# Squares and cubic of a recurrent scan in a PSUM bank of their own, router logits in the coupling bank

## What was changed

The squares (sq) and the cubic are no longer tensors in SBUF but two halves of one PSUM bank. The logits give up their bank and take the columns of the coupling bank that lie behind the coupling. In a chunk with both scan and expert layer, TensorE now makes the logits in stage 0 ahead of the coupling products, once q_new is written, and in stage 1 its coupling waits until VectorE has read them. VectorE reads them (copy and maximum) as the first thing of stage 1; these two links leave the table, and so their load of 90 each.

```diff
--- before.py
+++ after.py
@@ -103,8 +103,6 @@
         th = sb("th", [P, NH, B])
         th_hi = sb("th_hi", [P, NH, B], F16)
         th_lo = sb("th_lo", [P, NH, B], F16)
-        sq = sb("sq", [P, NH, B])
-        cubic = sb("cubic", [P, NH, B])
         base = sb("base", [P, NH, B])
         p_raw = sb("p_raw", [P, NH, B])
         p_now = sb("p_now", [P, NH, B])
@@ -157,7 +155,10 @@
         ps_up = [pb(f"ps_up{i}", [P, GC]) for i in range(3)]
         ps_out = pb("ps_out", [P, 2 * H])
         ps_scan = pb("ps_scan", [P, GC])
-        ps_logit = pb("ps_logit", [P, GC])[:, 0:E]
+        ps_logit = ps_scan[:, SW:SW + E]
+        ps_cube = pb("ps_cube", [P, GC])
+        sq = ps_cube[:, 0:SW].rearrange("p (n b) -> p n b", n=NH)
+        cubic = ps_cube[:, SW:2 * SW].rearrange("p (n b) -> p n b", n=NH)
         ps_coupled = ps_scan[:, 0:SW].rearrange("p (n b) -> p n b", n=NH)
 
 
@@ -304,6 +305,8 @@
         VECTOR, SCALAR = ([[] for _ in range(2 * STG)] for _ in range(2))
         vector_load, scalar_load = [0, 0, 0, 200] * SPC, [0] * STG
         for link, i in enumerate(ROUTE_AT):
+            if link < 2:
+                continue
             VECTOR[i].append(("route", link, 0))
             vector_load[i] += 90
         VECTOR_ROOM, SCALAR_ROOM = 1280, 1220
@@ -806,6 +809,8 @@
 
                     if scan and k == 3:
                         p_next(c, s)
+                    if ffn and i == ROUTE_PICK:
+                        ffn_work(c - 1, [("route", 0, 0), ("route", 1, 0)])
                     early = pieces[i][:1]
                     for piece in early:
                         split_low(piece)
@@ -857,16 +862,19 @@
                 last.then_inc(xT_mm, 1)
 
             def logits(f):
-                if not first(f):
-                    pe.wait_ge(route_step, LINKS * (f - 1) + 2)
                 for n in range(NH):
                     last = mm(ps_logit, q_new[:, n, :, :].rearrange("p s b -> p (s b)"), router[:, n, :],
                               start=(n == 0), stop=(n == NH - 1))
                 last.then_inc(logit_mm, 1)
 
-            def couple(c, s, k):
+            def couple(c, s, k, route):
                 n = c * STG + 4 * s + k
                 pe.wait_ge(th_hi_ok, n + 1)
+                if route == "logits":
+                    pe.wait_ge(y_ok, n + 1)
+                    logits(c - 1)
+                elif route == "picked":
+                    pe.wait_ge(route_step, LINKS * (c - 1) + 2)
                 for m in range(NH):
                     to = slice(m * P, (m + 1) * P)
                     acc = ps_scan[:, m * B:(m + 1) * B]
@@ -936,10 +944,9 @@
                     if scan and not ffn and STG - NC <= i < STG - 1:
                         x_transposed(i + 1 - (STG - NC))
                     if scan:
-                        couple(c, s, k)
+                        couple(c, s, k, {0: "logits", ROUTE_PICK: "picked"}.get(i) if ffn else None)
                     elif ffn and i == 0:
                         pe.wait_ge(y_ok, NC * STG + 1)
-                    if ffn and i == 0:
                         logits(c - 1)
                     if ffn and before:
                         for kind, g, j in MATRIX[i + STG]:
```

## The program it belongs to

```python
def _derivative(q, p, drive, coupling, bias):
    i_couple = jnp.tanh(q) @ coupling.T
    dq = q - q ** 3 / 3.0 - p + drive + i_couple + bias
    dp = EPSILON * (q + ALPHA - BETA * p)
    return (dq, dp)
# rk4: q, p = step(q, p, drive_t), both clipped to +-20; the trace of q goes on
shared = silu(x @ ws_gate) * (x @ ws_up) @ ws_down
probs = softmax(x @ router_w)          # E = 32
topw, topi = top_k(probs, 4);  topw = topw / sum(topw)
hmid = silu(einsum('th,ehi->eti', x, w_gate)) * einsum('th,ehi->eti', x, w_up)
routed = einsum('eti,te,eih->th', hmid, combine, w_down)   # combine holds topw
out = x_in + shared + routed           # H = 256, I = 96, shared width 512
```

## Baseline

| what | value |
|---|---|
| time, median of 3 runs | 343.44 us (342.77 to 343.53) |
| the profiled execution | 343.63 us, its span 341.6 us |
| TensorE matmul (PE) busy | 289.7 us, 85% |
| VectorE (DVE) busy | 275.5 us, 81% |
| ScalarE (ACT) busy | 229.1 us, 67% |
| GpSimd (POOL) busy | 152.4 us, 45% |
| granted TensorE clock, mean | 0.997 |

### Profiler output for the unedited kernel

The page is one execution under the profiler, slowest core; times in us unless marked ns, Lnnn a source line. Parts: engine busy times, 40 slices in busy tenths (PEclk is TensorE's granted clock), DMA queues, the critical chain, the costliest instruction groups (busy, mean ns, idle before and its releaser), DMA issues.

```text
span 341.6 us, 9690 instructions
## 1 busy us (share of the span) xinstructions
PE 289.7 (85%) x2711; PEld 159.5 (47%) x2711; DVE 275.5 (81%) x1137; ACT 229.1 (67%) x1022; POOL 152.4 (45%) x364
## 2 busy tenths in 40 slices
PE   3345386778889999999999999999999999999994
PEld 2223243334445555555555555545555555554552
DVE  1677879999899878889898889888888888876460
ACT  5779877777777686766767676676677667653230
POOL 3666445455345455554455445443554355410000
PEclk9999999999999999999999999999999999999998
DMA  6997870411824341433233233323331233153352
GB/s 156 249 246 163 242 247 3 125 31 26 162 49 45 33 80 32 63 66 68 40 61 61 46 61 61 61 46 61 61 58 38 42 61 61 31 109 61 61 95 61
DMA packets 83325, 28.42 MB, mean 83 GB/s; under 512 B 76866, under 2 KB 82788, under 8 KB 83300
## 3 DMA queue, kind: packets, MB, share of 16 engines
q1 hardware_dynamic: 83300, 28.13, 40.5%
HBM read 12.39 MB, written 1.05 MB: 39 GB/s over the span
## 4 chain that ended last, share of the span: by engine, by line
DVE 38%; issue 19%; PE 17%; ACT 15%; POOL 5%; DMA 1%; DVEq 1%; SPq 1%; POOLq 0%; ACTq 0%
DVE hid L771 12%; PE ps_gate L886 6%; DVE cubic L661 4%; DVE base L681 4%; PE ps_up L886 4%; DVE hid L781 3%; PE ps_out L923 3%; DVE y L689 3%; POOL th_lo L433 3%; ACT th_hi L518 2%; ACT sq L522 2%; DVE p_raw L652 2%; DVE q_raw L692 2%; ACT th L519 2%; ACT y_by L525 2%
## 5 line engine op out<-in xcount | busy, mean ns | idle before, releaser
L433 POOL TENSOR_TENSOR th_lo<-th,th_hi 128x64 f16<-128x64 f32 x128 | 46.1, 360 | 97.9 <-ACT th L519 97.9
L771 DVE SCALAR_TENSOR_TENSOR hid<-ps_up,comb,silu 128x96 f32<-128x96 f32 (+2 forms) x288 | 71.1, 296 | 8.4 <-issue 3.4
L923 PE MATMUL ps_out<-wd,hidT 128*128 128x512 f16 x224 | 77.0, 378 | 0.4 <-DMA hidT<-hid 0.3
L878 PE MATMUL ps_scan<-th_lo,coup_hi 128*128 128x32 f16 x256 | 43.4, 183 | 26.4 <-POOL th_lo L433 25.3
L518 ACT ACTIVATE th_hi<-y 128x64 f16<-128x64 f32 x96 | 24.3, 253 | 58.1 <-DVE y L689 57.2
L925 PE MATMUL ps_out<-wd,hidT 128*128 128x256 f16 x224 | 60.9, 272 | 0.0
L873 PE MATMUL ps_scan<-th_hi,coup_hi 128*128 128x32 f16 x256 | 45.4, 182 | 17.1 <-ACT th_hi L518 16.6
L781 DVE TENSOR_TENSOR hid<-hid 128x256 f16<-128x256 f32 x112 | 50.9, 467 | 2.8 <-ACT hid L585 1.5
L873 PEld LDWEIGHTS ps_scan<-th_hi,coup_hi 128*128 128x128 f16 x256 | 25.0, 98 | 45.2 <-ACT th_hi L518 33.6
L874 PE MATMUL ps_scan<-th_hi,coup_hi 128*128 128x32 f16 x256 | 44.4, 178 | 0.0
L876 PE MATMUL ps_scan<-th_hi,coup_lo 128*128 128x32 f16 x256 | 44.3, 178 | 0.0
(11 more groups left out here) (106 smaller groups left out, 739.5 us busy)
## 6 DMA issues: line engine op xcount, KB each, us to landing
stage_g<-in_L_ffn_w_gate_dram SPq DMA_DIRECT2D x8, 384.0 KB, 6.0
stage_u<-in_L_ffn_w_up_dram SPq DMA_DIRECT2D x8, 384.0 KB, 6.3
stage_d<-in_L_ffn_w_down_dram SPq DMA_DIRECT2D x4, 768.0 KB, 5.7
out_dram<-x_tok SPq DMA_DIRECT2D x32, 32.0 KB, 1.6
x_tok<-in_x_dram SPq DMA_DIRECT2D x4, 224.0 KB, 6.1
hidT<-hid SPq DMA_TRANSPOSE x56, 3.1
stage_g<-in_L_ffn_ws_gate_dram SPq DMA_DIRECT2D x2, 256.0 KB, 3.8
stage_u<-in_L_ffn_ws_up_dram SPq DMA_DIRECT2D x2, 256.0 KB, 3.6
```

The lines of the kernel that those rows point to most:

```text
L433: tt(th_lo[:, :, :], th[:, :, :], th_hi[:, :, :], sub).then_inc(th_lo_ok, 1)
L771: last = stt(out=hid[:, g % HS, a:b], in0=up_bank(g)[:, a:b], scalar=CSCALE if e is None else comb[:, e:e + 1], in1=silu_slot(g)[:, a:b], ...
L878: mm(acc, coup_hi[:, 0, to], th_lo[:, 0, :], start=False, stop=False)
L923: mm(ps_out[:, :], hidT[:, g, i, :], wd[:, tile, :, :].rearrange("p a h -> p (a h)"), start=(g == 0 and i == 0), stop=False, skip_group_ch ...
```

## Timing with the edit

The kernel now needs 2.8% less time.

The changed kernel took 334.05 us (333.71 to 334.16, 4 runs) against 343.49 us before in the same job, a ratio of 0.972 (95% interval 0.968 to 0.975). Its profiled span is 332.1 us against 341.6.

The account below looks back on a forecast made before the run. It took TensorE to hold the kernel from the third chunk on, with 5.4 us of waits between 120 and 264 us. Gains of 1.8 us (logits) and 1.5 us (PSUM), together 3.3 us, gave 340.1 us, range 337.2 to 343.2.

Parts of the forecast that it names:

- From the third chunk on, only 5.4 us of TensorE's waits can be won in 144 us.: Between 120 and 264 us TensorE waited only 5.4 us, all for th_lo; work not shortening its stream or these waits is off-path.
- the 19.9 us of other waits: TensorE's waits claimed to lie ahead of 120 us, where the scan's own chain counts: 19.9 of 25.3 us.
- The logits fill the wait for th_lo; half is given back; 1.8 us.: Stage 0, seven chunks: logits fill TensorE's 0.61 us wait, expert matmuls start 0.5 us sooner; at most 3.5 to 4, half kept: 1.8.
- Cubic and base will behave like y.: VectorE's cubic and base, with one operand in PSUM, expected to behave like y, which never took over 225 ns.
- Most of that is slack under TensorE; 1.5 us.: VectorE's saving on cubic and base: mostly slack; some shortens early chunks and remaining th_lo waits, estimate 1.5 us.
- 9 us for the cubic "plus the long bases": VectorE time saved by leaving SBUF: 128 times 0.07 us is 9 us, plus the long bases, unsized.
- The step that was missing: the table.: Packing of VectorE's and ScalarE's work into the stages; it does not appear in the prediction, which gave it no size.
- Writing to PSUM may cost more: Strongest way to the other side: writing cubic and squares to PSUM costs more than to SBUF; chance of slower 0.12.
- The sum behind the 346 us: Slower case, costlier PSUM writes or logits delaying the coupling: 0.5 us in seven chunks, as much again from the chain: 346 us.

## Looking back

### Why the kernel became faster, and why the prediction of 340.1 us was wrong

The main cause: VectorE's instructions with two SBUF inputs collided with GpSimd's additions, and the change gives two of them in every stage (the cubic, and base) one input from PSUM instead. With everything else held equal (logits moved, the work of each stage as before) the kernel took 342.26 us with squares and cubic in SBUF and 329.00 us with both in PSUM: that is 13 us, or 4.1% by their ratios to the kernel before (0.996 and 0.955). The whole change gave only 9.4 us, because a part of it that the prediction did not count, the repacked table, took 5 us back.

This is the lock told in the Trainium skill, SBUF — State Buffer, section "SBUF: two separate sides": the port pair that VectorE and GpSimd share is held for a whole instruction, and a VectorE instruction with two SBUF inputs needs it when the GpSimd instruction reads SBUF; whichever starts first keeps it. The traces agree: before, 14 bases with x_first started behind GpSimd's 0.73 us addition, took 534 to 784 ns, and each ended 79 to 82 ns after it, while 8 that started ahead of it took 224 to 226 ns. With its first input in PSUM, base took 223 to 225 ns in all 14 cases in which it started behind the same addition.

The steps of the prediction, one by one:

- **"From the third chunk on, only 5.4 us of TensorE's waits can be won in 144 us." Wrong, and the first failed step.** It took the waits view as the bound. That view counts idle time from the modelled end of the matmul before, 0.18 us after its start, while matmuls of this kind start 0.026 us apart; so it takes about 0.15 us off each stall and does not show the short ones. Counted from start to start (less the usual 0.026, 0.11 or 0.216 us, and stalls of over 0.03 us alone), TensorE stood 12.7 us in 44 stalls ahead of coupling products in that window before, 7.4 us in 34 in the changed kernel, and 3.9 us in 27 in the changed kernel with every stage's work as before. A steady chunk took 35.9, 34.6 and 33.7 us in these three kernels, and the differences are nearly those of the stalls (about 3.2, 1.8 and 0.85 us for each chunk). The bound was also not the whole of what could be won: of the 9.4 us, 3.2 were won ahead of the fourth chunk. And the 19.9 us of other waits do not all lie ahead of 120 us: 18.4 do, and 1.4 lie behind 264 us.
- **"The logits fill the wait for th_lo; half is given back; 1.8 us." Right in size, but the gain came in part by another way.** With the new order and the early pick-up alone, squares and cubic in SBUF and every stage's work as before, the kernel gained 0.43% (0.21% to 0.66%), 1.5 us. The logits do fill the wait, the coupling of stage 0 ends at the same moment, and the expert products start 0.44 us sooner. In a steady chunk, though, the coupling of stage 1 ended no sooner than before (4.15 us after q_raw's start in both), so none of the 0.44 us had reached the scan there. What shortened the step was y of stage 1, 0.19 us sooner, as VectorE had done the picks and the next links of the routing earlier. That the size fits is luck to that extent. No run moves the order without the pick-up, so their shares stay open.
- **"Cubic and base will behave like y." Right.** Cubic 226 ns in the median, at most 233; base at most 226, where it had been up to 784.
- **"Most of that is slack under TensorE; 1.5 us." The term that was mis-sized: it is worth 13 us.** Two errors were in it. The saving itself was counted as 9 us for the cubic "plus the long bases"; it was 5.4 us for the cubic (34.4 to 29.0 us; less than 9, because the 0.07 us came from a median of 284 ns and a floor of 211, while the mean of all 128 was 269 ns and is 227 after) but 11 us for base (the two kinds that collided, with x_first and x_last, 25.4 to 14.4 us), the larger part. The cubic alone in PSUM, which frees base, took 337.14 us; the squares alone, which free the cubic, took 345.63, both with the repacked table, against 349.21 us with neither. And it was not slack: base stands in VectorE's queue ahead of expert products and y, and y starts the next stage. Where base had taken 0.78 us, y came 1.44 us after the last coupling product; in the changed kernel it comes 0.89 us after it. And in one steady chunk of the kernel before, a base of 0.66 us instead of 0.22 made its step longer by just this 0.44 us (9.70 against at most 9.27).
- **The step that was missing: the table.** The prediction put it at nothing and gave no reason. The two routing links left the table that packs the stages, and with them their load of 180. The packer then put two subtractions of 256 columns, each with two SBUF inputs, into stage 3 of the chunk. With that load counted as before, the changed kernel took 329.00 us in place of 334.05; with only those two subtractions moved back, 329.93. With squares and cubic in SBUF the same repacking cost as much by the ratios, 1.7% against 1.8% (349.21 against 342.26 us). In stage 3 the first of them stretched th_lo from 0.31 to 0.47 us, on TensorE's path, and the second delayed q_raw; the stage grew from 1.77 to 2.63 us, and the first step of a steady chunk from 8.86 to 9.88.
- **"Writing to PSUM may cost more": no.** ScalarE's squares went from 240 to 208 ns. The Trainium skill, ScalarE: Activation LUTs, section "Step-by-step: what each stage is for", has PSUM as the faster target of ScalarE, and the trace agrees; with the squares alone in PSUM, though, the kernel gained 1.0% over the same kernel with neither (345.63 against 349.21 us), and that holds the freed cubic too, so this write is at most about a quarter of the 4.1%. The sum behind the 346 us does not come out either: 0.5 us in each of seven chunks, and as much again, is 7 us, which gives 350.

In ratios the three parts are 0.996 (order and pick-up), 1.017 (table) and 0.960 (PSUM), with the product 0.972. That the product fits says nothing, as each is the ratio of two kernels that stand next to each other. The test is that the PSUM part came out alike with either table (0.960 and 0.959), and the table's with squares and cubic in either memory (1.017 and 1.018). What stays open is which share of the squares' 1.0% is the free cubic and which is the cheaper write; no run here parts them.

### What to carry to other kernels

Where VectorE and GpSimd work side by side, look at the minimum, median and maximum of each small VectorE instruction with two SBUF inputs: here a floor of 0.21 to 0.22 us with a maximum of 0.78 was a collision, and a PSUM bank for one input ended it. Bound what a change can win by start-to-start gaps of the engine that holds the kernel, not by its listed waits, when its instructions overlap. And when a change takes an item out of a build-time packer, print the packed table before and after: what else moved can take back a good part of the gain, here 5 of some 13 us.

### What the runs showed of the hardware that was not expected

- A VectorE instruction of 64 columns and two SBUF inputs can take 3.5 times its floor (784 against 224 ns) from one collision, and GpSimd suffers as well: its th_lo took 0.47 us instead of 0.31 beside a VectorE subtraction.
- With its first input in PSUM the same instruction costs no more: base has the same floor (223 to 224 ns with x_first) from PSUM as from SBUF. With its output in PSUM too, the cubic's floor rose by only 7 ns, 211 to 218.
- A ScalarE square of 64 columns took 208 ns into PSUM and 240 ns into SBUF.
